# Router logits from turned residual rows, and written-out programs behind the last scores

## The diff under test

The router's transposes take x1 in place of the normalised rows, one step earlier. The gate rows are made centred and negative once at the start, so that the mean drops out, and the scale of the second norm goes into ScalarE's exponential. Routing moves one step forward, and the counts of the last three pairs have a bank of their own. Behind step 15 each engine gets a written-out program; the last multiply of the probabilities is VectorE's, the others remain GpSimd's. VectorE's first weight subtractions wait until GpSimd has issued all rows, and there are 40 idle matmuls in place of 46.

```diff
+            bank = ps_scores[:, 0, 0:32] if r >= LATE_PAIR else ps_scores[:, 2, 32:64]
...
+            dve.wait_ge(ld_gate, 48)
+            done.done(dve.tensor_reduce(gate_mean[:, 0:1], gate_in[0:EXPERTS, :], AX.X, ALU.add))
+            done.done(dve.tensor_scalar(gate_mean[:, 1:2], gate_mean[:, 0:1], 1.0 / DIM, None, ALU.mult))
+            dve.tensor_scalar(gate_in[0:EXPERTS, :], gate_in[0:EXPERTS, :], gate_mean[:, 1:2], -1.0, ALU.subtract, ALU.mult
+                              ).then_inc(gate_centred, 1)
...
+                    pe.wait_ge(gate_centred, 1)
...
+            def turn_x1(t):
+                pe.wait_ge(x1_ready, t + 1)
+                wait(pe, x1T_ready, t)
+                for c in range(DC):
+                    op = pe.transpose(ps_x1T[:, c * P:(c + 1) * P], x1[:, t % 2, c * P:(c + 1) * P], ident[:, :])
+                op.then_inc(x1_turned, 1)
...
+                act.activation(gexp[:, p], ps_logits[:, p], ACT.Exp, scale=l2[:, p, 1:2]).then_inc(gated, 1)
...
# GpSimd, behind the steps
+            mark_tokens(PAIRS - 3)
+            pool.wait_ge(slots_ready, PAIRS - 2)
+            dispatch(PAIRS - 3, 0)
+            second_norm(LAST - 2)
+            dispatch(PAIRS - 3, 1)
+            second_norm(LAST - 1)
+            mark_tokens(PAIRS - 2)
+            mark_tokens(PAIRS - 1)
+            pool.wait_ge(slots_ready, PAIRS - 1)
+            dispatch(PAIRS - 2, 0)
+            second_norm(LAST)
+            dispatch(PAIRS - 2, 1)
+            pool.wait_ge(slots_ready, PAIRS)
+            dispatch(PAIRS - 1, 0)
+            dispatch(PAIRS - 1, 1)
+            pool.memset(sent[:, :], 0.0).then_inc(rows_sent, 1)
...
# ScalarE, behind the steps
+            copy_probs(LAST - 1)
+            copy_x1(LAST - 2)
+            second_rows(LAST - 3)
+            gate_exp(LAST - 2)
+            second_rows(LAST - 2)
+            copy_probs(LAST)
+            copy_x1(LAST - 1)
+            second_rows(LAST - 1)
+            gate_exp(LAST - 1)
+            copy_x1(LAST)
+            gate_exp(LAST)
+            second_rows(LAST)
...
# VectorE, behind the steps
+            done.mark(dve.tensor_reduce(row_sum[:, p, 0:8], probs[:, p, 0:8], AX.X, ALU.add))
+            place(PAIRS - 3)
+            first_residual(LAST - 2)
+            second_stats(LAST - 2)
+            dve.wait_ge(exped1, TILES)
+            done.done(dve.reciprocal(row_inv[:, :], row_sum[:, p]))
...
+            done.done(dve.tensor_scalar(norm[:, p], row_inv[:, :], nan, None, ALU.add))
+            low_probs(LAST - 1, 0)
+            low_probs(LAST - 1, 1)
+            dve.tensor_tensor(probs[:, p], probs[:, p], norm[:, p, :, None].to_broadcast([P, HEADS, KEYS]), ALU.mult).then_inc(normed, 1)
+            begin(PAIRS - 2)
+            first_residual(LAST - 1)
+            find(PAIRS - 2)
+            second_stats(LAST - 1)
...
+            choose(PAIRS - 2)
+            low_probs(LAST, 0)
+            low_probs(LAST, 1)
+            counts_of(PAIRS - 2)
+            place(PAIRS - 2)
+            first_residual(LAST)
+            second_stats(LAST)
+            begin(PAIRS - 1)
+            find(PAIRS - 1)
...
+            choose(PAIRS - 1)
+            counts_of(PAIRS - 1)
+            place(PAIRS - 1)
...
+                    if t == 0:
+                        dve.wait_ge(rows_sent, 1)
                     dve.wait_ge(w1_high, t + 1)
...
# TensorE, behind the steps
+            turn_probs(LAST - 1)
+            turn_x1(LAST - 2)
+            attend(LAST - 1, lambda: router(LAST - 2))
+            turn_probs(LAST)
+            turn_x1(LAST - 1)
+            counts(PAIRS - 2)
+            attend(LAST, lambda: router(LAST - 1))
+            turn_x1(LAST)
+            router(LAST)
+            counts(PAIRS - 1)
...
-                        keep_busy(46)
+                        keep_busy(40)
```

More of the change, by code:

```diff
@@ L121, in build @@
         minus = sb("minus", [P, 1])
+        sent = sb("sent", [P, 1])
         act_scratch = sb("act_scratch", [P, 1])
@@ L261, in build @@
         x1_ready, stats2_ready, ln2_ready = (sem(n) for n in ("x1_ready", "stats2_ready", "ln2_ready"))
-        z2_ready, z2_turned, z2T_ready, logits, gated = (sem(n) for n in ("z2_ready", "z2_turned", "z2T_ready", "logits", "gated"))
+        z2_ready, x1_turned, x1T_ready, logits, gated = (sem(n) for n in ("z2_ready", "x1_turned", "x1T_ready", "logits", "gated"))
         gated_read = sem("gated_read")
@@ L300, in build, with steps @@
         PAIRS = TILES // 2
+        LAST = TILES - 1
+        LATE_PAIR = PAIRS - 3
         CONSTS = 7
         block = held.enter_context(nc.Block())
-        def steps(step, job=None, jobs_after=None):
+        def steps(step, job=None, jobs_after=None, end=TILES):
             jobs_after = jobs_after or JOBS_AFTER
-            for s in range(-2, TILES + 7):
+            for s in range(-2, end):
                 step(s, s % 2, s // 2)
@@ L360, in step @@
                     sp.dma_start(out[t * P:(t + 1) * P, :], x1[:, p]).then_inc(x1_stored[p], 16)
-            steps(step)
+            steps(step, end=TILES + 3)
             for k in range(2):
@@ L455, in dispatch, with second_norm @@
                                             z2[:, (2 * r + k) % RING, q], None).then_inc(dispatched[r % 2], 16)
+            def second_norm(t):
+                p = t % 2
+                pool.wait_ge(stats2_ready, t + 1)
+                wait(pool, z2_ready, t - 1)
+                done.done(pool.tensor_tensor(l2[:, p, 0:1], mv2[:, p, 1:2], eps_c[:, :], ALU.add))
+                done.done(pool.tensor_tensor(l2[:, p, 1:2], l2[:, p, 0:1], power[:, 0:1], ALU.pow))
+                pool.tensor_scalar(l2[:, p, 2:3], mv2[:, p, 0:1], l2[:, p, 1:2], -1.0, ALU.mult, ALU.mult).then_inc(ln2_ready, 1)
             def step(s, j, i):
@@ L484, in step @@
                     split()
+                    if exists(s - 3) and s < LAST:
+                        second_norm(s - 3)
                     normalise()
+                    if s == LAST:
+                        second_norm(s - 3)
                 if s == 2:
                     first_norms(*NORMS[2])
[L490 to L500, removed]
+                r = i - 3
+                if exists(r, PAIRS) and s < LAST:
+                    if j == 0:
                         mark_tokens(r)
@@ L563, in _, with copy_probs @@
                 job(n, *JOBS[n])
-            def step(s, j, i):
[L567 to L574, removed]
+            def copy_probs(t):
+                for h in range(2):
+                    act.wait_ge(turned, 2 * t + h + 1)
+                    if h == 0:
+                        wait(act, attended, t)
+                    act.activation(pT[:, 0, 4 * h:4 * h + 4].rearrange("p c n -> p (c n)"), ps_pT[:, h],
+                                   ACT.Copy).then_inc(p_high, 1)
@@ new lines, in second_rows, with copy_x1 @@
+            def second_rows(t):
+                p = t % 2
+                act.wait_ge(ln2_ready, t + 1)
+                if t >= RING:
+                    dispatch_done(act, (t - RING) // 2)
+                act.activation(z2[:, t % RING, :, 0:DIM], x1[:, p, None, :].to_broadcast([P, 2, DIM]), ACT.Identity,
+                               bias=l2[:, p, 2:3], scale=l2[:, p, 1:2]).then_inc(z2_ready, 1)
+            def copy_x1(t):
+                act.wait_ge(x1_turned, t + 1)
+                wait(act, logits, t)
+                act.activation(x1T[:, :, :].rearrange("p c n -> p (c n)"), ps_x1T, ACT.Copy).then_inc(x1T_ready, 1)
@@ new lines, in gate_exp, with probs_exp @@
+            def gate_exp(t):
+                p = t % 2
+                act.wait_ge(ln2_ready, t + 1)
+                act.wait_ge(logits, t + 1)
+                wait(act, gated_read, t - 1)
+                act.activation(gexp[:, p], ps_logits[:, p], ACT.Exp, scale=l2[:, p, 1:2]).then_inc(gated, 1)
+            def probs_exp(t):
+                j = t % 2
+                act.wait_ge(centred, t + 1)
+                act.activation(probs[:, j, 0:8], probs[:, j, 0:8], ACT.Exp, scale=-1.0).then_inc(exped0, 1)
+                act.wait_ge(low_ready, t + 1)
+                for n in range(8, HEADS):
+                    at = (n - 8) * KEYS
+                    op = act.activation(probs[:, j, n], ps_scores[:, 1, at:at + KEYS], ACT.Exp, scale=-1.0,
+                                        bias=row_low[:, n:n + 1], accum_out=row_sum[:, j, n:n + 1])
+                op.then_inc(exped1, 1)
@@ L576, in step @@
+            def step(s, j, i):
+                if exists(s - 2):
+                    copy_probs(s - 2)
                 t = s + 1
@@ L583, in step @@
                     op.then_inc(xn_ready, 1)
[L585 to L591, removed]
+                if exists(s - 4):
+                    second_rows(s - 4)
                 t = s + 2
@@ L600, in step @@
                                    bias=ln_nb[:, t:t + 1], scale=ln_r[:, t:t + 1]).then_inc(z1_ready, 1)
[L602 to L626, removed]
```

(163 more changed lines are left out.)

111 lines of the change are left out of this document (19 added, 92 removed).

## What the kernel has to compute

```python
x = x + jnp.tanh(g_xattn[0]) * xattn(_layernorm(x), ctx, ...)          # 16 heads of 64, 64 keys
xf = _layernorm(x).reshape(T, d)                                       # T = 2048, d = 256
probs = jax.nn.sigmoid(xf @ gate_w.T)                                  # 16 experts
top_vals, sel = jax.lax.top_k(probs, 2)
weights = top_vals / (top_vals.sum(-1, keepdims=True) + 1e-06)
ranks = cumulative count of each expert's rows - 1                     # capacity 320
padded = rows scattered to slot = sel * capacity + rank
h = jax.nn.gelu(padded @ w1);  y = h @ w2                              # 256 -> 512 -> 256
x = x + jnp.tanh(g_ffn[0]) * (gathered y * weights).sum(over the two experts)
```

## Where the time went without the edit

| what | value |
|---|---|
| median of 3 (lowest to highest) | 355.79 us (351.86 to 360.7) |
| profiled execution: its own time, its span | 354.44 us, 352.6 us |
| busy share PE, PEld, DVE, ACT, POOL | 89%, 77%, 68%, 59%, 54% |
| 108 to 140 us, steps in full flow: PE busy, granted clock | 32.0 of 32.0 us, 1.00 |
| 160 to 166 us: PE busy, granted clock | 3.65 of 6.00 us, 0.73 |
| 178 to 184 us: PE busy, granted clock | 1.92 of 6.00 us, 0.65 |
| 197 to 203 us: PE busy, granted clock | 5.37 of 6.00 us, 0.50 |
| 213 to 313 us, experts: PE busy, granted clock | 100.0 of 100.0 us, 1.00 |

### Profiler output for the unedited kernel

How to read it: one execution, slowest core, us unless ns; L and a number is a source line. 1 busy time by engine, 2 the same in 40 slices (tenths; PEclk the granted TensorE clock), 3 DMA queues, 4 the chain that set the end, 5 groups by cost and what they waited for, 6 DMA issues and landing times. The chain is left out here.

```text
span 352.6 us, 6235 instructions
## 1 busy us (share of the span) xinstructions
PE 313.8 (89%) x2081; PEld 271.2 (77%) x2083; DVE 240.7 (68%) x571; ACT 207.5 (59%) x569; POOL 191.5 (54%) x233
## 2 busy tenths in 40 slices
PE   8998999899999999997639699999999999999800
PEld 2466778699988889996624399999999999999800
DVE  0688887457877878776663059888888887787300
ACT  1465868478888887674470046666666666665300
POOL 7044338735577778775676004456555555566660
PEclk9999999899999999998969699999999999999965
DMA  6999998000012111111222735988888787854440
GB/s 194 262 329 232 166 187 198 26 18 16 17 45 76 62 47 45 48 48 46 75 90 76 235 115 156 266 213 211 206 209 200 196 195 196 199 131 45 47 52 7
DMA packets 40635, 45.68 MB, mean 130 GB/s; under 512 B 5446, under 2 KB 34651, under 8 KB 40603
## 3 DMA queue, kind: packets, MB, share of 16 engines
q1 hardware_dynamic: 33138, 35.78, 36.8%
q0 software_dynamic: 7424, 9.48, 14.8%
q10 hardware_dynamic: 40, 0.02, 0.0%
HBM read 28.02 MB, written 17.24 MB: 128 GB/s over the span
## 5 line engine op out<-in xcount | busy, mean ns | idle before, releaser
L521 POOL DMA_INDIRECT out_dram<-wqT,diag x48 | 73.5, 1531 | 78.7 <-DMA out_dram<-wqT,diag 39.0
L1154 PE MATMUL ps_scores<-value_t,score_t 128*128 128x320 f32 x384 | 60.1, 313 | 0.0
L1154 PEld LDWEIGHTS ps_scores<-value_t,score_t 128*128 128x128 f32 x384 | 57.4, 190 | 0.4 <-issue 0.3
L1067 PE MATMUL ps_scores<-score_t,xn 128*128 128x512 f32 x192 | 55.0, 432 | 0.0
L1101 PE MATMUL ps_out<-value_t,pT 128*128 128x256 f32 x384 | 53.3, 291 | 0.2
L1101 PEld LDWEIGHTS ps_out<-value_t,pT 128*128 128x128 f32 x384 | 48.1, 194 | 0.8 <-DVE x L802 0.6
L1067 PEld LDWEIGHTS ps_scores<-score_t,xn 128*128 128x128 f32 x192 | 37.3, 194 | 7.1
L650 ACT ACTIVATE ps_scores<-ps_scores 128x640 f32<-128x640 f32 x30 | 20.6, 688 | 33.8 <-PE ps_scores L1154 33.7
L477 POOL TENSOR_TENSOR probs<-probs,norm 128x1024 f32<-128x1024 f32 x16 | 30.5, 1905 | 16.4 <-DVE norm L843 16.4
L454 POOL DMA_INDIRECT padded<-z,slot_row x32 | 33.8, 1055 | 8.9 <-issue 6.5
L624 ACT ACTIVATE probs<-ps_scores,row_low 128x64 f32<-128x64 f32 x128 | 38.0, 327 | 0.5 <-DVE row_low L875 0.5
(11 more groups left out here) (171 smaller groups left out, 633.8 us busy)
## 6 DMA issues: line engine op xcount, KB each, us to landing
raw<-in_L_ffn_w_dram SPq DMA_DIRECT2D x16, 512.0 KB, 4.8
wo_sb<-in_L_ffn_w_dram SPq DMA_DIRECT2D x16, 512.0 KB, 4.0
padded<-empty SPq DMA_DIRECT2D x2, 2064.0 KB, 28.3
diag<-padded SPq DMA_DIRECT2D x16, 258.0 KB, 5.0
out_dram<-x SPq DMA_DIRECT2D x16, 128.0 KB, 1.7
padded<-empty SPq DMA_DIRECT2D x1, 1032.0 KB, 31.2
diag<-padded SPq DMA_DIRECT2D x16, 64.5 KB, 5.0
wq_sb<-in_L_xattn_Wq_dram SPq DMA_DIRECT2D x1, 1024.0 KB, 7.6
```

What stands on the lines that cost most here:

```text
L521: pool.indirect_dma_start(out, bass.IndirectOffsetOnAxis(ap=xg[0:SLOTS[k], r, k, TOKEN:TOKEN + 1].bitcast(U32), axis=0), y[0:SLOTS[k], j, ...
L1067: op = pe.matmul(dst, xn[:, j, a, c], mv, start=False, stop=last)
L1154: op = pe.matmul(ps_scores[:, f, 0:CAPACITY], w1_hl(p, a)[:, c, f * P:(f + 1) * P], x_hl(p, b)[:, c], start=c == 0 and (a, b) == PARTS[0], ...
```

## Forecast, written ahead of the run

TensorE bounds attention and experts; between them a chain of VectorE slots, GpSimd dispatches, fetch and TensorE. Minus 3.1 (queue), some 4.5 (slots), plus 0.5 (start) sum to minus 7.1, clock 1 to 2 more: 347.5 us, range 342.5 to 352.5.

## On the chip

New time over old: 0.9848, so faster.

| | before | changed |
|---|---|---|
| median (lowest to highest) | 355.72 us (351.86 to 360.7) | 346.23 us (344.88 to 347.41) |
| ratio to before, 95% interval | | 0.9848 (0.9807 to 0.9888) |
| profiled execution: time, span | 354.44, 352.6 us | 346.99, 345.2 us |

The account below looks back on a forecast made before the run.

Parts of the forecast that it names:

- The queue: Last slots to TensorE's restart: 13.9 us becomes about 10.8, with no older rows queued and VectorE's subtractions held back; minus 3.1.
- The slots: Between last scores and last slots: slots written some 4.5 us earlier, through fewer waits, an earlier norm and a shorter router chain.
- third part: Last router chain before the last slots: it skips the normalised rows; no size of its own within the 4.5 us.
- the waits: Ahead of attention behind the last scores: TensorE no longer waits 2.45 and 1.48 us for normalised rows; part of 4.5.
- The start: Ahead of the first transposes: centring the gate rows adds three small dependent VectorE operations; plus 0.5 us, at most about 1.
- The clock: First expert rows: a shorter idle gap before them may keep TensorE at full clock; 1 to 2 us more gain.
- Full flow and experts: Attention steps and expert stage: both TensorE-bound; no gain in the steps, and the experts only shift.
- The strongest rival: Behind the last scores: one engine's fixed order blocks another, only the queue term stays; about 353 us; no separate chance given.

## Looking back

### Why the prediction held in its time and failed in two of its terms

**The time.** Forecast were 347.5 us with a range of 342.5 to 352.5; measured were 346.23. By the ratio to the kernel before, 0.9848, the gain is 1.5% or about 5.4 us, where the forecast took 8.3 off the 355.79 it started from. It lies inside the 2% to which the forecast gave 0.37, while it leaned to more (0.57).

**The main cause.** The wait between the last slots and the experts at full speed became 6.75 us shorter in the traces: from the last slots to the second expert's turned rows 21.39 us before, 14.64 after. The two effects in it are GpSimd's issues, which no longer run beside VectorE's large subtractions nor behind older rows (3.88 us up to TensorE's restart), and TensorE's clock behind a shorter idle gap in front of the experts (2.87). With VectorE's wait for the last dispatch taken out of the changed kernel, two issues took 1.89 and 1.97 us instead of 0.96, the second expert's rows came 3.2 us later, and the kernel took 351.48 us, ratio 1.000 to before (0.9898 to 1.0103). With that wait alone added to the kernel before, the same stretch shrank by 5.2 us in the trace, and the ratio was 0.9951 (0.9913 to 0.9989). Both intervals lie apart from that of the whole change (0.9807 to 0.9888), so the wait is needed for the gain but isn't all of it.

**The queue, forecast at minus 3.1 us: right, a little small.** From the last slots to the restart of TensorE it was 14.07 before and 10.19 after, minus 3.88. The issues account for 3.23 of it, close to the forecast; the rest lies between the last issue's end and the restart (5.00 instead of 5.65), which the forecast took as fixed. Some 1.7 of the 3.88 hang on holding VectorE's subtractions back; the other 2.15 are left when that is undone, and go with the new order, in which GpSimd is idle when the slots come. Added alone to the kernel before, VectorE's wait brought 2.30 (11.77 from the slots to the restart).

**The slots, forecast 4.5 us earlier: this step failed.** They came 2.66 earlier counted from the last score products, and 0.33 counted from the start. The forecast's third part, that the last router chain skips the normalised rows, held: from the last residual rows to the last slots it was 8.76 us before (8.81 in two more traces with the old order) and 6.26 after (6.26 to 6.28 in four more traces with the new order), minus 2.50. The part that failed is the waits. The forecast added up TensorE's waits for normalised rows (2.45 and 1.48) as if they would vanish. Others took their place (0.58, 1.44, 1.19 and 0.46, at the counts and ahead of the attention of the last two tiles), and the last attention started only 1.68 us earlier. That lead was lost again in it: half of the last attention took 2.67 us instead of 1.66, as TensorE's clock was granted at 0.72 at 171 to 177 us, and the last residual rows came only 0.16 earlier. The kernel before had lost about as much to the clock one tile earlier.

VectorE's multiply, taken as free, stretched a GpSimd power operation beside it from 0.57 to 1.51, and the next exponential waited for that. On GpSimd it costs more even so: between its dispatches it moved the slots from 26.86 to 28.90 us behind the last scores, 0.93 by the later norm and 1.10 by the clock, in 347.95 us altogether (ratio 0.9885, 0.9847 to 0.9924, which overlaps that of the change); ahead of the dispatches it moved them to 29.61, in 353.59 us (ratio 1.0067, 0.9962 to 1.0171).

**The start, forecast at plus 0.5, at most 1: this step failed.** The first transposes began at 6.61 instead of 3.77 us, and 2.15 of that reached the first scores. The forecast counted three small operations. In the trace they run from 4.70 to 6.46 one behind the other, the last of them 1.14 us long, ending just behind a GpSimd memset at 6.18. With the centring left out the transposes began at 3.80 and the last expert product came 2.14 earlier. Why the first of the three began at 4.70, when the data released TensorE at 3.77 in the kernel before, stays open.

**The clock, forecast at 1 to 2 us as an extra: it came, with 2.87 in the trace.** The stretch from restart to the second expert's rows took 7.32 us at a mean clock of 0.56, and 4.45 at 1.00. In the kernel before with 57 idle matmuls instead of 46, which fills the gap and changes nothing else, it took 4.38 at 1.00. That kernel's ratio was 1.0017 (0.9947 to 1.0087), so how much of the clock's part is in the measured 1.5% is open. The clock doesn't fall behind such a gap every time: ahead of the attention of the second-last tile a gap of 2.45 us was followed by 0.51 in the profiled execution of the kernel before, and one of 2.43 by 1.00 in that of the same kernel with VectorE's wait added, which acts only later.

**Full flow and experts, forecast unchanged: right.** The score steps took 118.93 instead of 118.75 us, the experts up to the last product 128.57 instead of 128.75. The strongest rival, an order in which one engine blocks another so that only the queue's term is left (353 us), did happen in part, at the counts, at the power operation and ahead of the last two attentions, but 2.66 us were left.

The traces' sum is +2.15 + 0.18 - 2.66 - 3.88 - 2.87 - 0.18 - 0.14 = -7.4 us. The two misses, 1.65 too little at the start and 1.8 too much at the slots, went in the same direction, and the clock and the queue, both forecast too small, made up for a good half of them in the traces. That the traces' sum lies so near the forecast's (-7.1, and 1 to 2 more) is luck in part.

### What to carry to other kernels

When a stage ends in transfers that GpSimd issues, look at what VectorE runs beside the issues: without holding four large two-operand subtractions back behind the last issue, no gain of the whole rewriting was resolved here, and that wait, added alone to the kernel before, brought 0.5%. A wait that is taken away is a gain only as far as the next operand is ready; read the next two releasers of that engine before the wait is put into the sum. Preparation of a small weight ahead of the first transposes delays all that hangs on them (2.15 us to the first scores here), though the result is needed only some 55 us later; that another place is free wasn't tried.

### What the runs showed of the hardware

An indirect transfer's issue of rows took 0.95 to 1.08 us (the first of all 1.27), and 1.66 to 1.97 beside a VectorE subtraction of 128x1024 elements that reads two SBUF operands; with the subtractions held back all four took 0.95 to 0.96. The Trainium skill, "SBUF — State Buffer", section "Who interferes with whom", reports a probe in which a VectorE tensor_tensor didn't stall a transfer; here one slowed the issue, and the measurement decides. By the Trainium skill's rule there, a VectorE instruction with two SBUF inputs contends with a GpSimd instruction that reads SBUF. These rows fit it, as the issue reads the slots in SBUF.

An idle gap of 2.46 us behind 11.5 us of nearly unbroken matmuls was followed by half clock in the kernel before; one of 0.59 behind 10.05 us wasn't in the changed kernel. A gap of nearly the same length at another place (2.45 and 2.43 us) was followed by a granted clock of 0.51 in one trace and of 1.00 in another, so the length of the gap alone doesn't tell it.

The experts are held by more than TensorE. The lines of the adds to the output, their releasers (us, times) and their times to landing, in the trace of before and then in the changed kernel:

```profile
  DMA out_dram<-wqT,diag: 39.0, 13
...
DMA to landing us min/median/max: 3.1/4.3/8.0
```

```profile
  DMA out_dram<-wqT,diag: 41.4, 14
```

Nearly every expert's adds wait for those of an expert before to land, and a landing took between 3.1 and 8.0 us in the trace of before. When one is late near the end, an earlier TensorE is worth less than its lead: with the centring left out, 20.74 us lay behind the last product instead of 19.10. That this makes the spread of the times, which is as large as the effects in question here, isn't shown.
